# Metaformer layer: the next image's q and k loaded in eight pieces over twelve steps in place of one step

## The chip, the cores and the metric

The kernel runs on one core of one Trainium2 chip. The metric is the device time of one execution in microseconds (us), the median of several runs.

## The reference

The input x is 8 images of 64 x 64 tokens with 256 channels, float32. One layer is computed: attention along rows, then along columns, with a depthwise convolution beside it, and after it a layer of eight experts in which each token goes to one. Cut to what matters:

```python
q = xn @ Wq.T + bq;  k = (xn @ Wk.T + bk) * scaling;  v = xn @ Wv.T + bv   # xn: x normalised
lepe = conv5x5_depthwise(v) + blepe
attn_w = softmax(einsum('bhqnd,bhknd->bhnqk', qr, kr) + mask_w)            # along each row
v1 = einsum('bhnqk,bhknd->bhqnd', attn_w, vr)
attn_h = softmax(einsum('bqwnd,bkwnd->bwnqk', qr, kr) + mask_h)            # along each column
out = einsum('bwnqk,bkwnd->bqwnd', attn_h, v1)
x = x + (out + lepe) @ Wo.T + bo
# then: logits of eight experts, a place in an expert's list for each token,
# relu(tokens @ w1 + b1) @ w2 + b2 times the probability, added to x
```

## The kernel before, in words

The kernel has four stages, one after the other. The first goes over the rows of every image: it makes q, k and v, does the attention along rows, and writes q and k (transposed, as channels x tokens) to the DRAM arrays q_cols and k_cols, and the result v1 to v1_rows. The second is the convolution, one channel after another; its result goes to lepe_rows. The third goes over the columns and is the one that changes. The fourth is the experts' layer.

The column stage has 128 steps, 16 to an image, each for four columns (256 tokens). An image is numbered b from 0 to 7 and a step in it s from 0 to 15. In a step the work of several neighbouring steps is in flight: the scores of step s, the weighted values of step s - 1, the sum with lepe of step s - 2, the product with Wo and the sum with x (x2) of step s - 3, the logits of step s - 5. Each engine has its own written order of a step's parts, and they meet through semaphores that count steps. TensorE (PE) does the products, ScalarE (ACT) the exponentials, VectorE (DVE) the masks, maxima and sums. GpSimd (POOL) copies the four columns of the next step out of the image in SBUF into the small tiles c_q and c_k (L1460) and adds the tile lepe_in (L1468).

The two images in hand lie in the SBUF array big: q_of[b % 2] and k_of[b % 2], each 128 partitions x 2 x 4096 values, 4 MB. They are filled by load_image, which SyncE (SP) issues. SP issues all other transfers of this stage as well, on one queue and in the order of its program. In step s these are:

- x_r for step s - 2 (L545) and the two halves of lepe_in for step s - 1 (L556);
- in step 3 alone, load_image(b + 1): two transfers of 4 MB, with 16 KB in a row of each partition and channel half (L516);
- the two halves of out for step s - 3 (L571), for which SP waits until x2 is there;
- the two halves of the logits for step s - 5 (L577); in step 6 also the logits of the image before, back from DRAM (L530);
- v1_in for step s + 1 (L522).

The tiles x_r, lepe_in, v1_in, x2_st and lg_st have two buffers, so that the logits of a step (DVE, L1061) can be written when the store of the logits two steps before has landed, and SP can load lepe_in when the sum two steps before is done. POOL waits in step 15 of an image until the next image has landed (qk_load), and then copies its first four columns. Image 0 is loaded ahead of the stage, when the third quarter of the convolution has been stored; behind it on the queue come v1_in of step 0 and sixteen stores of lepe of 512 KB each (L503).

Of the kernel before, what the change touches and what calls it, by code (L numbers as in the profile page):

```python
# [36 lines left out]
T_RING = 4  # L37
RUN = 8
RUNS = 3


class Step:
# [35 lines left out]
def need(eng, sem, count):  # L78

    if not isinstance(count, int) or count > 0:  # L80
        eng.wait_ge(sem, count)
# [30 lines left out]
def metaformer_kernel(nc, x, mask_h, mask_w, wqT, bq, wkT, bk, wvT, bv, bands, blepe, woT, bo,  # L112
# [4 lines left out]
    IMG_TOK = H * W  # L117
    KC = C // P
# [37 lines left out]
    with ExitStack() as ctx:  # L156
# [3 lines left out]
        def sem(name):  # L160
            return ctx.enter_context(nc.semaphore(name))
# [36 lines left out]
        with ExitStack() as attention:  # L198
# [41 lines left out]
            with ExitStack() as conv_only:  # L240
                band = conv_only.enter_context(nc.sbuf_tensor("band", [P, T_RING, GROUP, BLOCKS * P], F32))

                v_run = conv_only.enter_context(nc.sbuf_tensor("v_run", [P, RUNS, RUN, SPOTS], F32))

# [80 lines left out]
        qk_load = [sem(f"qk_load{n}") for n in range(2)]  # L325
# [52 lines left out]
        def token_rows(dram, q):  # L378

            return dram[bass.ds(q.index * ST, ST), :].rearrange("(t p) c -> p t c", p=P)  # L380
# [13 lines left out]
        def tokens_cols(dram, q, s2):  # L394

            img = dram[bass.ds(q.b * IMG_TOK, IMG_TOK), :].rearrange("(h w) c -> h w c", w=W)
            cols = img[:, bass.ds(q.s * LINES, LINES), :].rearrange("h (t s2) c -> h t s2 c", s2=2)
            return cols[:, :, s2, :]
# [3 lines left out]
        def _(sp):  # L402
# [108 lines left out]
                sp.dma_start(big[:, k], v_t[k]).then_inc(v_back, 16)  # L511
            store_slice(2)

            def load_image(b):
                for dst, src in ((q_of[b % 2], q_t), (k_of[b % 2], k_t)):
                    sp.dma_start(dst.rearrange("p (c n) -> p c n", c=KC),  # L516
                                 src[:, :, b * IMG_TOK:(b + 1) * IMG_TOK].rearrange("c p n -> p c n")
                                 ).then_inc(qk_load[b % 2], 16)

            def load_v1(q):  # L520
                need(sp, o_ready, LAST + q.index - 1)
# [10 lines left out]

            sp.wait_ge(lepe_first[2], 16 * 2)
            sp.wait_ge(lepe_stored[2], 16 * 2 * (IMGS - 1))
            load_image(0)
            sp.wait_ge(conv_ready, C // 2)
            load_v1(Step(0, 0))
            store_slice(3)

            def by_columns(s):  # L540
                q = s.plus(-2)
                if q.valid:

                    need(sp, x2_ready, q.index - 1)
                    sp.dma_start(x_r[:, q.par], token_rows(xb_t, q)).then_inc(xr_load[q.par], 16)  # L545
                q = s.plus(-1)
                if q.valid:
                    if q.at(0, 0):
                        for n in range(SLICES):
                            sp.wait_ge(lepe_first[n], 16 * 2)  # L550
                    if q.at(1, 0):
                        for n in range(SLICES):
                            sp.wait_ge(lepe_stored[n], 16 * 2 * (IMGS - 1))
                    need(sp, lepe_added, q.index - 1)
                    for e in range(2):
                        sp.dma_start(lepe_in[64 * e:64 * e + 64, q.par],  # L556
                                     lepe_t[bass.ds(q.index * ST, ST), P * e:P * e + P].rearrange(
                                         "(l h) c -> h l c", h=H)).then_inc(lepe_load[q.par], 16)
                if s.valid and s.s == 3:
                    if s.b == 0:  # L560
                        sp.wait_ge(lepe_stored[3], 16 * 2 * (IMGS - 1))
                        sp.wait_ge(lepe_first[3], 16 * 2)
                    if s.b + 1 < IMGS:

                        need(sp, staged, 2 * STEPS * s.b)
                        load_image(s.b + 1)
                q = s.plus(-3)
                if q.valid:
                    sp.wait_ge(x2_ready, q.index + 1)
                    for s2 in range(2):  # L570
                        sp.dma_start(tokens_cols(out_t, q, s2), x2_st[64 * s2:64 * s2 + 64, q.par]  # L571
                                     ).then_inc(x2_stored[q.par], 16)
                q = s.plus(-5)
                if q.valid:
                    sp.wait_ge(lg_ready, q.index + 1)
                    for s2 in range(2):
                        sp.dma_start(tokens_cols(lg_t, q, s2), lg_st[64 * s2:64 * s2 + 64, q.par]  # L577
                                     ).then_inc(lg_stored[q.par], 16)
                if s.valid and s.b > 0 and s.s == LOGITS_BACK:
                    load_logits(s.b - 1)  # L580
                q = s.plus(1)
                if q.valid:
                    load_v1(q)
# [11 lines left out]
        def _(pe):  # L595
# [109 lines left out]
            for ch in range(C):  # L705
# [5 lines left out]
                if ch % 2 == 0:  # L711
                    need(pe, conv_done, ch // 2 - len(ps_c) + 1)
                bank = ps_c[ch // 2 % len(ps_c)][:, SPOTS * (ch % 2):SPOTS * (ch % 2) + SPOTS].rearrange(
                    "p (b r) -> p b r", b=IMGS)
                v_ch = v_run[:, ch // RUN % RUNS, ch % RUN, :].rearrange("p (b r) -> p b r", b=IMGS)

# [120 lines left out]
        def _(act):  # L837
# [74 lines left out]
            for g in range(C // RUN):  # L912
                k, at = g // runs_a_slice, g % runs_a_slice
                load_bands(2 * g + 1)
                if k >= 2 and at == 0:
                    act.wait_ge(v_back, 16 * (k - 1))

                need(act, conv_ready, (RUN // 2) * (g - RUNS + 1))
                nc.scalar.activation(v_run[:, g % RUNS],
                                     big[:, k % 2, :, RUN * at:RUN * at + RUN].rearrange("p n c -> p c n"), ACT.Copy  # L920
# [446 lines left out]
        def _(pool):  # L1367
# [81 lines left out]
            def by_columns(s):  # L1449
                q = s.plus(-4)  # L1450
                if q.valid:
                    inverse_deviation(q.par, TT, stat2, q.index, 1e-5, eps2, rstd2)
                q = s.plus(1)
                if q.valid:

                    need(pool, qk_load[q.b % 2], 32 * (q.b // 2 + 1))
                    need(pool, s_ready, LAST + q.index - 1)
                    cols = slice(q.s * LINES, q.s * LINES + LINES)
                    for dst, src in ((c_q, q_of), (c_k, k_of)):
                        nc.gpsimd.tensor_copy(  # L1460
                            dst[:, q.par].rearrange("p c (w h) -> p c w h", h=H),
                            src[q.b % 2].rearrange("p (c h w) -> p c w h", c=KC, w=W)[:, :, cols, :]
                        ).then_inc(staged, 1)
                q = s.plus(-2)
                if q.valid:
                    need(pool, o_done, LAST + q.index + 1)
                    need(pool, lepe_load[q.par], 32 * (q.turn + 1))
                    nc.gpsimd.tensor_tensor(o2[:, q.par], o2[:, q.par], lepe_in[:, q.par], ALU.add  # L1468
                                            ).then_inc(lepe_added, 1)
                at = s.index - STEPS - SCATTER_FIRST  # L1470
                if at >= 0:
                    i, first = at // STEPS, at % STEPS * SCATTER_EACH
                    if first == 0:
                        pool.wait_ge(r_slots_ready, i + 1)
                    if first < RT:
                        scatter_tokens(first, min(SCATTER_EACH, RT - first))
                        if first + SCATTER_EACH >= RT:
                            slots_written(i)
# [142 lines left out]
```

## Time and profile before

| | |
|---|---|
| median of 3 runs | 4749.78 us (4748.46 to 4751.4) |
| the profiled execution | 4760.86 us |
| its span, first to last instruction | 4759.1 us |
| mean granted TensorE clock | 0.941 of full speed |
| PE busy | 4093.4 us (86%) |
| DVE busy | 3188.1 us (67%) |
| ACT busy | 2601.0 us (55%) |
| POOL busy | 2171.5 us (46%) |
| transfers of q_cols and k_cols into big | 8 and 8, 4096 KB each |

An engine's busy time is the sum of its instructions' times; the share is that of the span. The stages differ, so a share of the whole span doesn't tell what limits one of them. The profile is of one execution, whose times are all measured from its first instruction.

### The profile page before, as it was taken

How to read it: one execution, taken by the hardware profiler on the slowest of the kernel's cores; microseconds unless marked ns; L12 is line 12 of the kernel's file. 1: busy time of each engine (PE TensorE's matmuls, PEld its weight loads, DVE VectorE, ACT ScalarE, POOL GpSimd, SP SyncE). 2: the span in 40 equal slices, each digit the busy share in tenths (PEclk: the TensorE clock that was granted, in tenths of full speed). 3: DMA queues.
4: the chain of work that ended last, by engine and by line, in shares of the span. 5: the costliest groups of instructions: out<-in, count | busy, mean ns of one | idle time of the engine just before them, and what ended most of it. 6: DMA issues, size and time to landing. Idle time of an engine off the chain costs nothing.

```text
span 4759.1 us, 140278 instructions
## 1 busy us (share of the span) xinstructions
PE 4093.4 (86%) x55380; PEld 3738.4 (79%) x55380; DVE 3188.1 (67%) x6028; ACT 2601.0 (55%) x6569; POOL 2171.5 (46%) x2266
## 2 busy tenths in 40 slices
PE   6989888989798868787778881899999999999996
PEld 6888877878787757677767781888888898988995
DVE  5777776777543346676667672677777777777775
ACT  4767666767632257666656670444444454544443
POOL 2222222222100035576657677356556565665665
PEclk9999999999899879998889895999999999999998
DMA  6777777777689986545655552032122313132000
GB/s 178 219 203 214 202 200 200 216 202 214 176 185 314 255 213 206 173 129 183 189 176 144 172 136 101 25 109 96 61 83 76 109 45 113 43 112 104 9 0 1
DMA packets 834068, 688.28 MB, mean 145 GB/s; under 512 B 385464, under 2 KB 790352, under 8 KB 825024
## 3 DMA queue, kind: packets, MB, share of 16 engines
q1 hardware_dynamic: 738656, 510.49, 37.7%
q0 software_dynamic: 60000, 127.81, 8.0%
q10 hardware_dynamic: 34816, 41.95, 3.6%
q8 instruction: 385, 6.31, 0.6%
q14 instruction: 211, 1.73, 0.1%
HBM read 637.40 MB, written 292.67 MB: 195 GB/s over the span
## 4 chain that ended last, share of the span: by engine, by line
PE 67%; issue 10%; DMA 9%; DVE 6%; POOL 5%; SPq 2%; ACT 1%; DVEq 0%; POOLq 0%; ACTq 0%
PE ps_t L826 12%; PE ps_s L809 12%; PE ps_p L685 8%; PE ps_s L618 5%; PE ps_t L630 5%; PE ps_t L642 5%; PE ps_p L692 4%; PE ps_p L751 4%; PE ps_p L719 3%; DMA tok_g<-slot_table,slots_of 3%; DMA gate_logits<-lg_st 2%; PE ps_p L650 2%; PE ps_s L719 2%; PE ps_t L719 2%; PE ps_p L764 1%
## 5 line engine op out<-in xcount | busy, mean ns | idle before, releaser
L826 PE MATMUL ps_t<-w2x,h_high 128*128 128x256 f32 x4544 | 846.6, 288 | 30.8 <-DVE h_low L1313 30.8
L826 PEld LDWEIGHTS ps_t<-w2x,h_high 128*128 128x128 f32 x4544 | 719.6, 194 | 43.3 <-DVE h_low L1313 36.9
L826 PE MATMUL ps_t<-w2x,h_low 128*128 128x256 f32 x2272 | 647.3, 285 | 0.0
L968 ACT ACTIVATE h_raw<-ps_s,w1x 128x512 f32<-128x512 f32 x568 | 392.1, 690 | 450.4 <-PE ps_s L809 434.3
L809 PE MATMUL ps_s<-fT_high,w1x 128*128 128x512 f32 x2272 | 618.6, 394 | 6.8 <-DMA w1x<-w_halves,weights_of 2.9
L1313 DVE TENSOR_TENSOR h_low<-h_raw,h_high 128x512 fp32r<-128x512 f32 x568 | 383.2, 687 | 337.6 <-ACT h_high L971 337.6
L849 ACT ACTIVATE r_ex<-r_sc,r_max 128x64 f32<-128x64 f32 x2048 | 504.3, 335 | 79.7 <-DVE r_max L1042 79.7
L849 ACT ACTIVATE c_ex<-c_sc,c_max 128x64 f32<-128x64 f32 x2048 | 501.7, 335 | 33.5 <-DVE c_max L1042 32.2
L809 PEld LDWEIGHTS ps_s<-fT_high,w1x 128*128 128x128 f32 x2272 | 422.5, 188 | 101.4 <-issue 8.4
L1506 POOL DMA_INDIRECT xg<-out,tok_g x300 | 316.4, 1055 | 404.6 <-DVE yo L1301 218.2
L1430 POOL TENSOR_TENSOR xb_st<-x_in,bo_sb 128x512 f32<-128x512 f32 x128 | 167.2, 1307 | 683.7 <-DMA x_in<-in_x 683.7
L826 PEld LDWEIGHTS ps_t<-w2x,h_low 128*128 128x128 f32 x2272 | 439.5, 193 | 0.0
L957 ACT ACTIVATE fT_high<-ps_p 128x512 fp32r<-128x512 f32 x144 | 78.4, 597 | 536.8 <-PE ps_p L791 536.8
L971 ACT ACTIVATE h_high<-h_raw 128x512 fp32r<-128x512 f32 x568 | 359.1, 632 | 18.0
L809 PE MATMUL ps_s<-fT_low,w1x 128*128 128x512 f32 x1136 | 356.1, 395 | 0.0
L1553 POOL DMA_INDIRECT out<-yo,tok_s x284 | 288.8, 1017 | 86.5 <-issue 86.5
L1460 POOL COPY c_q<-big 128x512 f32<-128x512 f32 x128 | 138.7, 1084 | 377.9 <-issue 376.3
L1415 POOL DMA_INDIRECT slot_table<-r_pair,r_slot_i x256 | 260.0, 1015 | 72.8 <-issue 70.2
L856 ACT ACTIVATE r_exT<-ps_t 128x1024 f32<-128x1024 f32 x128 | 131.1, 1024 | 265.0 <-PE ps_t L630 265.0
L751 PE MATMUL ps_p<-wo_sb,oT_sb 128*128 128x256 f32 x1024 | 261.2, 400 | 11.7 <-issue 11.2
L1406 POOL TENSOR_SCALAR veps<-mv 128x2 f32<-128x2 f32 x256 | 60.8, 237 | 439.5 <-DVE mv L1071 420.4
L809 PEld LDWEIGHTS ps_s<-fT_low,w1x 128*128 128x128 f32 x1136 | 213.7, 188 | 49.4
(188 smaller groups left out, 9467.6 us busy)
## 6 DMA issues: line engine op xcount, KB each, us to landing
band<-in_bands ACTq DMA_DIRECT2D x128, 320.0 KB, 5.8
v_rows<-v_st SPq DMA_DIRECT2D x256, 132.0 KB, 3.5
v_in<-v_rows SPq DMA_DIRECT2D x128, 264.0 KB
x_in<-in_x SPq DMA_DIRECT2D x128, 256.0 KB, 3.8
xb_rows<-xb_st SPq DMA_DIRECT2D x256, 128.0 KB, 3.5
q_cols<-r_q SPq DMA_DIRECT2D x128, 256.0 KB, 3.0
k_cols<-r_k SPq DMA_DIRECT2D x128, 256.0 KB, 3.6
lepe_rows<-big SPq DMA_DIRECT2D x64, 512.0 KB, 10.1
```

The source lines that it names most:

```text
L685: last = nc.tensor.matmul(ps_p[bank][:, ST * m:ST * m + ST], wt[part][:, c, P * m:P * m + P], x_[:, c, :], start=(k + m == 0), stop=(k == ...
L719: last = nc.tensor.matmul(bank[:, :, to], band[:, g % T_RING, ch % GROUP, P * (BLOCKS - 1 - blk):P * (BLOCKS - blk)], v_ch[:, :, of], star ...
L751: last = nc.tensor.matmul(ps_p[1][:, C * t:C * t + C], oT_sb[:, e, P * t:P * t + P], wo_sb[:, e, :], start=(e == 0), stop=(e == 1))
L809: last = nc.tensor.matmul(ps_s[:, f % 2, :], w1_hl[par][w_][:, c, P * f:P * f + P], x_[:, c, :], start=(k == 0), stop=(k == 3 * KC - 1))
L826: last = nc.tensor.matmul(ps_t[:, C * i:C * i + C], x_[:, f, rows], w2_hl[par][w_][:, f, :], start=(k == 0), stop=(k == 3 * FB - 1))
L849: last = nc.scalar.activation(ex[:, line, :], sc[:, line, :], ACT.Exp, bias=mx[:, line:line + 1])
L968: nc.scalar.activation(h_raw[:, f, :], ps_s[:, f % 2, :], ACT.Relu, bias=b1_sb[par][:, f:f + 1]).then_inc(relu_done, 1)
L971: nc.scalar.activation(h_high[:, f, :], h_raw[:, f, :], ACT.Copy).then_inc(h_high_done, 1)
L1313: nc.vector.tensor_tensor(h_low[:, f, :], h_raw[:, f, :], h_high[:, f, :].bitcast(F32), ALU.subtract).then_inc(h_low_done, 1)
L1415: nc.gpsimd.indirect_dma_start(out=slot_t, out_offset=bass.IndirectOffsetOnAxis(ap=r_slot_i[:, t:t + 1], axis=0), in_=r_pair[:, t, :], in_ ...
L1506: nc.gpsimd.indirect_dma_start(out=xg[n % RING][:, i, :], out_offset=None, in_=out_t, in_offset=bass.IndirectOffsetOnAxis(ap=tok_g[:, n % ...
L1553: nc.gpsimd.indirect_dma_start(out=out_t, out_offset=bass.IndirectOffsetOnAxis(ap=tok_s[:, par, i:i + 1], axis=0), in_=yo[par][:, i, :], i ...
```

## The change

load_image takes a piece number and a number of pieces, and loads 512 of the image's 4096 tokens of q and of k: two transfers of 512 KB, with 2 KB in a row of each partition and channel half. SP issues one piece in each of steps 2, 3, 5, 6, 8, 9, 11 and 12 of an image for the next image, at the place in the step where both whole transfers stood in step 3. Image 0 is loaded in eight pieces one behind the other. The semaphore qk_load counts 8 times as many transfers. In image 0 the wait until all of lepe has been stored, which stands ahead of the load, comes in step 2 for the first time and not in step 3.

```diff
--- before.py
+++ after.py
@@ -37,6 +37,9 @@
 T_RING = 4
 RUN = 8
 RUNS = 3
+
+PIECE_STEPS = (2, 3, 5, 6, 8, 9, 11, 12)
+PIECES = len(PIECE_STEPS)
 
 
 class Step:
@@ -511,11 +514,13 @@
                 sp.dma_start(big[:, k], v_t[k]).then_inc(v_back, 16)
             store_slice(2)
 
-            def load_image(b):
+            def load_image(b, piece, pieces):
+
+                n = IMG_TOK // pieces
                 for dst, src in ((q_of[b % 2], q_t), (k_of[b % 2], k_t)):
-                    sp.dma_start(dst.rearrange("p (c n) -> p c n", c=KC),
-                                 src[:, :, b * IMG_TOK:(b + 1) * IMG_TOK].rearrange("c p n -> p c n")
-                                 ).then_inc(qk_load[b % 2], 16)
+                    sp.dma_start(dst.rearrange("p (c n) -> p c n", c=KC)[:, :, n * piece:n * piece + n],
+                                 src[:, :, b * IMG_TOK + n * piece:b * IMG_TOK + n * piece + n].rearrange(
+                                     "c p n -> p c n")).then_inc(qk_load[b % 2], 16)
 
             def load_v1(q):
                 need(sp, o_ready, LAST + q.index - 1)
@@ -532,7 +537,8 @@
 
             sp.wait_ge(lepe_first[2], 16 * 2)
             sp.wait_ge(lepe_stored[2], 16 * 2 * (IMGS - 1))
-            load_image(0)
+            for piece in range(PIECES):
+                load_image(0, piece, PIECES)
             sp.wait_ge(conv_ready, C // 2)
             load_v1(Step(0, 0))
             store_slice(3)
@@ -556,14 +562,14 @@
                         sp.dma_start(lepe_in[64 * e:64 * e + 64, q.par],
                                      lepe_t[bass.ds(q.index * ST, ST), P * e:P * e + P].rearrange(
                                          "(l h) c -> h l c", h=H)).then_inc(lepe_load[q.par], 16)
-                if s.valid and s.s == 3:
+                if s.valid and s.s in PIECE_STEPS:
                     if s.b == 0:
                         sp.wait_ge(lepe_stored[3], 16 * 2 * (IMGS - 1))
                         sp.wait_ge(lepe_first[3], 16 * 2)
                     if s.b + 1 < IMGS:
 
                         need(sp, staged, 2 * STEPS * s.b)
-                        load_image(s.b + 1)
+                        load_image(s.b + 1, PIECE_STEPS.index(s.s), PIECES)
                 q = s.plus(-3)
                 if q.valid:
                     sp.wait_ge(x2_ready, q.index + 1)
@@ -1453,7 +1459,7 @@
                 q = s.plus(1)
                 if q.valid:
 
-                    need(pool, qk_load[q.b % 2], 32 * (q.b // 2 + 1))
+                    need(pool, qk_load[q.b % 2], 32 * PIECES * (q.b // 2 + 1))
                     need(pool, s_ready, LAST + q.index - 1)
                     cols = slice(q.s * LINES, q.s * LINES + LINES)
                     for dst, src in ((c_q, q_of), (c_k, k_of)):
```

## Rows read from the trace of the kernel before

**Rows 1.** Window of the column stage: PE, PEld, DVE, ACT, POOL busy; clock; DMA; GB/s

```profile
...
1650.00:2850.00 1200.00, 942.52 (x20275) 869.80 (x20276) 793.03 (x1701) 755.83 (x2415) 749.42 (x827) 0.89 0.60 174
...
```

**Rows 2.** The chain that ended last, in order of time: start, length, what

```profile
...
1848.64 22.13 DMA gate_logits<-lg_st
...
```

**Rows 3.** Who waited for whom in the column stage: total us, times, longest

```profile
...
POOL o L1468 <- DMA lepe_in<-lepe_rows: 148.4, 10, 42.7
...
DVE lg_st L1061 <- DMA gate_logits<-lg_st: 79.1, 6, 13.8
...
```

**Rows 4.** Timeline around the load in image 1: start, length, engine, line

```profile
...
1845.31 0.60 SPq L516 DMA_DIRECT2D big<-q_cols  x1
1845.96 0.47 SPq L516 DMA_DIRECT2D big<-k_cols  x1
...
1847.95 1.30 SPq L577 DMA_DIRECT2D gate_logits<-lg_st  x2
...
1849.93 8.41 SPq L545 DMA_DIRECT2D x_r<-xb_rows  x1
1858.39 8.12 SPq L556 DMA_DIRECT2D lepe_in<-lepe_rows  x2
...
1870.91 0.36 DVE L1061 SCALAR_TENSOR_TENSOR lg_st<-ps_p,rstd,gb_sb 128x8 f32<-128x8 f32 x2 [12.69 <-DMA gate_logits<-lg_st]
...
1873.46 1.27 POOL L1468 TENSOR_TENSOR o<-o,lepe_in 128x512 f32<-128x512 f32 x1 [15.92 <-DMA lepe_in<-lepe_rows]
```

**Rows 5.** Timeline, DVE's mask sum, once a step: images 1, 6, 7

```profile
...
1842.38 1.23 DVE L1035 TENSOR_TENSOR c_sc<-ps_s,masks 128x1024 f32<-128x1024 f32 x1 [1.39 <-PE ps_s L618]
...
1855.74 1.22 DVE L1035 TENSOR_TENSOR c_sc<-ps_s,masks 128x1024 f32<-128x1024 f32 x1
...
1877.20 1.23 DVE L1035 TENSOR_TENSOR c_sc<-ps_s,masks 128x1024 f32<-128x1024 f32 x1 [0.63 <-PE ps_s L618]
...
1884.47 1.22 DVE L1035 TENSOR_TENSOR c_sc<-ps_s,masks 128x1024 f32<-128x1024 f32 x1
...
2605.91 1.23 DVE L1035 TENSOR_TENSOR c_sc<-ps_s,masks 128x1024 f32<-128x1024 f32 x1 [0.29 <-PE ps_s L618]
...
2649.13 1.22 DVE L1035 TENSOR_TENSOR c_sc<-ps_s,masks 128x1024 f32<-128x1024 f32 x1
...
2748.38 1.22 DVE L1035 TENSOR_TENSOR c_sc<-ps_s,masks 128x1024 f32<-128x1024 f32 x1
...
2777.51 1.22 DVE L1035 TENSOR_TENSOR c_sc<-ps_s,masks 128x1024 f32<-128x1024 f32 x1
...
```

**Rows 6.** Windows: loads of images 0 and 1, a quiet stretch, within a load

```profile
1636.00:1657.00 21.00, 11.34 (x54) 9.86 (x52) 5.15 (x5) 0.00 (x0) 0.00 (x0) 0.82 0.98 399
...
1714.00:1745.00 31.00, 24.05 (x469) 22.12 (x468) 15.99 (x33) 17.31 (x56) 10.50 (x14) 0.78 1.00 356
...
1820.00:1845.00 25.00, 22.96 (x501) 21.57 (x501) 19.64 (x41) 19.69 (x60) 15.90 (x18) 1.00 0.58 154
...
1855.00:1860.00 5.00, 3.50 (x60) 3.16 (x50) 3.19 (x4) 4.27 (x13) 2.54 (x3) 1.00 0.99 419
...
1865.00:1870.00 5.00, 0.00 (x0) 0.00 (x0) 0.00 (x0) 0.00 (x0) 0.00 (x0) 0.50 1.00 337
...
```

**Rows 7.** Packets of the quiet stretch from 1820 to 1845 us

```profile
DMA packets 5862, 3.86 MB, mean 154 GB/s; under 512 B 1481, under 2 KB 5855, under 8 KB 5855
```

**Rows 8.** Timeline, SP's issues of one quiet step and the next step's first

```profile
...
1803.09 1.27 SPq L571 DMA_DIRECT2D out<-x_st  x2
...
1807.13 1.26 SPq L556 DMA_DIRECT2D lepe_in<-lepe_rows  x2
1809.75 2.02 SPq L571 DMA_DIRECT2D out<-x_st  x2
...
```

**Rows 9.** Timeline, POOL's sum that takes that lepe_in

```profile
...
1813.91 1.29 POOL L1468 TENSOR_TENSOR o<-o,lepe_in 128x512 f32<-128x512 f32 x1
...
```

**Rows 10.** DMA issues by line: count, KB each, median us to landing

```profile
...
q_cols<-r_q SPq DMA_DIRECT2D x128, 256.0 KB, 3.0
...
```

## The prediction

> **What bounds the kernel now.** I read the windows by stage first, then the chain that ended last, then the waits and the timeline of the stage that the diff touches. In the column stage no engine is full: of 1200 us PE is busy 943, DVE 793, ACT 756 and POOL 749, and the 16 DMA engines 0.60 of the time [rows 1]. So waits set its length, and the question is which.
>
> The chain names one that lasts long and comes back: it passes through a store of the logits that takes 22.13 us to land, and through a store of that kind in five of the six images 1 to 6, in the sixth through SP's own queue; one of them stands here [rows 2]. The waits agree: POOL waited 148.4 us for lepe_in, ten times, and DVE 79.1 us for stores of the logits, six times [rows 3]. The timeline shows why. SP issues the two transfers of 4 MB within 1.1 us. The logits' store behind them lands late, the issue of x_r then takes 8.41 us instead of the 0.47 that it takes in a quiet step, lepe_in takes 8.12, and DVE waits 12.69 us and POOL 15.92 [rows 4]. During this the DMA engines are full (0.99 to 1.00) and PE stands still, its clock granted at 0.50 of full speed, the 1.2 GHz level [rows 6]. Transfers that are small, and that the step needs, stand behind 8.4 MB that nobody needs for another ten steps.
>
> **What the stall costs.** DVE adds the mask once a step, so its L1035 is a clock of the steps [rows 5]. In image 1, steps 3 and 4 take 13.36 us together, 6.68 each, and step 5 takes 21.46. Steps 3 to 6 take 42.09 us in image 1 and 43.22 in image 6; over the six images with a load (first and last stand in the rows) they sum to 260.5. Image 7 has no load, and the same steps take 29.13 us. The gain has two measures. By image 7 it is 260.5 - 6 x 29.13 = 85.7 us; by the quiet steps of image 1 it is 260.5 - 24 x 6.68 = 100.2. Image 7 is written out behind PE's loop, where the others run in it, and no row says which measure is nearer; I take the middle, **93**.
>
> Image 0 loads image 1 too, within 1714 to 1745. There DMA is full and the clock is 0.78 on the mean, after a long wait that the change leaves alone, and PE is idle 31 - 24.05 = 7 us [rows 6]. The gain lies between 0 and 7; I take **4**, the middle rounded up.
>
> **What is added.** An image is now 16 transfers of 512 KB in place of two of 4 MB, so 14 more issues for each of eight images, 112 in all, and two issues in each of 56 steps. Three costs are to be weighed.
>
> First, the DMA engines' time. In the load 16 KB rows move at 419 GB/s [rows 6]. 2 KB rows are not in this stage. The quiet stretch moves packets of 658 bytes on the mean (3.86 MB in 5862) [rows 7] at 154 GB/s with a share of 0.58, which is 266 GB/s at full share [rows 6]. A piece of q and k, 1.05 MB, so takes between 2.5 and 3.9 us. If each packet has a fixed price beside its bytes, the two rates give it: on one engine 39.6 ns against 25.1, so some 14.5 ns; 2 KB then take 78 + 14.5 ns, about 354 GB/s, and a piece 3.0 us. A quiet step has 0.58 x 6.68 = 3.9 us of DMA work. Three steps with two pieces have 11.6 + 6.0 = 17.6 us, at worst 19.4, in 20.0. They fit, so the cost is nothing as long as SP issues in time.
>
> Second, SP's queue. A quiet step's issues run from 1803.09 to 1808.39, 5.3 us, and the next begin at 1809.75 [rows 8], when x2 is there; the piece's issues fill 1.12 us [rows 4], and its place is in this gap of 1.36. They just fit. But of the six such bursts between 1803 and 1845, the first of which stands in the rows, some are longer, up to 6.9, and the mean is 6.1. With a piece it is 7.3 in a step of 6.7: late by 0.6 in a piece's step, and earlier by 0.6 in the next quiet one. Queued behind a late piece are out, the logits, v1_in, x_r and lepe_in of the next step, and the tightest is lepe_in: its issue ends at 1808.39, POOL takes it at 1813.91 [rows 9], and 256 KB of q_cols in 1 KB rows land in 3.0 us [rows 10], so about 2.5 us are spare. The cost of a piece's step lies between 0 (the slack hides it) and 0.6 us (all shows). Three steps need 3 x 6.1 + 2 x 1.12 = 20.5 us of SP in 20.0, so 0.25 a piece shows if SP sets the pace: 56 x 0.25 = **14 us** is what I take, of 0 to 34.
>
> Third, image 0. It moves 8.39 MB at 399 GB/s in 21 us ahead of the stage [rows 6], with PE idle behind it. At 354 GB/s it takes 23.7, at 266 GB/s 31.5: between 0 and 10.5 more, I take **3**. SP's sixteen issues, about 9 us, fit in these 21 us.
>
> The earlier wait in image 0, in step 2, is priced at nothing: SP came to it in step 3 and issued at once, and the stores that it waits for were issued before step 0. The last piece is issued in step 12 and POOL wants it in step 15, so some 20 us cover its landing.
>
> **Sum.** 4760.9 - 93 - 4 + 14 + 3 = 4680.9 for the profiled execution. It is 11.1 us above the median of the runs, so the forecast for that is **4670 us**, with a range of its own of 4655 to 4690.
>
> **The rivals.**
>
> *The pieces cost nothing.* SP's lateness stays in the slack and the gain is the larger measure: 4749.8 - 100 - 7 = 4643. For it speaks that in steps without a load hardly anyone waits for a DMA [rows 3]; against it the burst's mean.
>
> *SP's queue becomes the bound.* All of 0.6 us shows in each piece's step, the gain is the smaller measure, and image 0 has its worst: 4749.8 - 86 + 34 + 10 = 4708. For it speaks the gap of 1.36 us, against it the spare 2.5 us of lepe_in.
>
> *Each transfer's fixed time is paid one after another (slower).* 256 KB land in 3.0 us [rows 10], of which the bytes are 0.6 at 419 GB/s; the other 2.4 would be engines' time. A piece is then 2 x (1.25 + 2.4) = 7.3 us of DMA, three steps need 11.6 + 14.6 = 26.2 in 20.0, 3.1 us for each of 56 pieces or 174, and image 0 takes 16 x 3.65 = 58 us, 37 more: 4749.8 - 97 + 174 + 37 = 4864. It decides from 5.9 us of DMA a piece on, where each piece eats the 1.7 us that it saves. Against it: a quiet step issues eight transfers, 8 x 2.4 = 19 us of such fixed time in 6.7, so it overlaps. The Trainium skill's page "DMA: Bandwidth & Descriptors" speaks for it: in "Bandwidth" it asks for transfers of 1 MiB or more, and in "Anatomy of one DMA — SWDGE (gpsimd) path" it fits 2.0 us plus bytes at 436 GB/s, an estimate of 3.2 us for 512 KB. By that sum, as an estimate from the page, the time would be about 4806 us; the trace's eight transfers a step don't agree that it is paid in turn.
>
> *The stall has another cause and stays.* Then 4750. Against it: image 7, with no load, has no such step.
>
> **Chances.** Forecast 0.50, nothing paid 0.20, SP the bound 0.20, fixed time in turn 0.06, no effect 0.04. The range leaves out the last two and goes from just under the second to just over the third: 4640 to 4712. Within 0.2% (9.5 us), about what a measurement of this kernel can tell from no change, lies only the fourth rival: faster 0.90, same 0.04, slower 0.06.
>
> **What would show it.** Right: no store of the logits of 22 us in the chain, POOL's wait for lepe_in down from 148 us to the 50 or so of image 0's start, step 5 of images 1 to 6 at 6.7 to 7.5 us, x_r issued in about 0.5 us, DMA at 0.8 to 0.95 in the pieces' steps, SP's pair at about 1.1 us. Wrong: new short waits of POOL or DVE for lepe_in or x_r in steps 3, 6 and 9, SP's issues without gaps, a landing of a piece far above 5 us, or image 0's load well beyond 24 us.

## The result, and the profile after

The changed kernel takes 4711.65 us (median of 5 runs, 4698.59 to 4718.52); the kernel before took 4749.78 in the runs beside it (5 runs, 4740.35 to 4756.71). The ratio is 0.9918, with an interval of 0.9897 to 0.9939: 0.8% faster, 38 us. The forecast was 4670, 80 us. The sign is right, and the time lies at the very top of the range, where the rival stood in which SP's queue is the bound. So the questions are whether the stall was worth what was forecast, and what kept back the other 42 us.

**The stall has gone.** The waits of the column stage, image 0's start included, in the changed kernel (engine, line and tile, what was waited for: us in total, times, longest):

```profile
PE ps_s L624 <- issue: 92.9, 45, 15.8
...
POOL o L1474 <- DMA lepe_in<-lepe_rows: 43.6, 3, 43.2
...
POOL veps L1412 <- DMA slot_table<-r_pair,r_slot_i: 28.9, 6, 5.5
...
DVE lg_st L1067 <- DMA gate_logits<-lg_st: 4.0, 1, 4.0
```

POOL's wait for lepe_in falls from 148.4 us to 43.6, of which 43.2 is image 0's start, and DVE's wait for the stores of the logits from 79.1 to 4.0 [rows 3]. The chain has no store of the logits any more [rows 2]. The starts of DVE's mask sum in image 1 answer to [rows 5]: the step with the stall, which took 21.46 us, takes 8.83, but the one behind it takes 8.06.

```profile
1848.48 1.23 DVE L1041 TENSOR_TENSOR c_sc<-ps_s,masks 128x1024 f32<-128x1024 f32 x1
...
1855.13 1.22 DVE L1041 TENSOR_TENSOR c_sc<-ps_s,masks 128x1024 f32<-128x1024 f32 x1
...
1863.96 1.23 DVE L1041 TENSOR_TENSOR c_sc<-ps_s,masks 128x1024 f32<-128x1024 f32 x1 [2.06 <-PE ps_s L624]
...
1872.02 1.22 DVE L1041 TENSOR_TENSOR c_sc<-ps_s,masks 128x1024 f32<-128x1024 f32 x1
```

**Something else has come.** Two of these waits have grown: PE's in the dense scores, for "issue", that is for nothing that the profile shows, and POOL's for the scatters into slot_table. The same lines of the kernel before:

```profile
PE ps_s L618 <- issue: 70.3, 39, 12.7
...
POOL veps L1406 <- DMA slot_table<-r_pair,r_slot_i: 13.0, 6, 3.1
```

PE's row holds the start of the stage and the end of each image (step 15) as well, and most of its growth comes without any load too (86.2 us in e1 below). What tells the kernels apart are PE's waits for "issue" in images 1 to 6 with step 15 left out, in whatever line they stand: 33.8 us before, 49.1 in the changed kernel, 27.1 in e1.

How one such wait looks, in step 2 of image 2, on SP's queue and then on PE (start, duration, line, operation, and in brackets the idle time before it):

```profile
1976.48 0.47 SPq L551 DMA_DIRECT2D x_r<-xb_rows  x1
1976.99 1.26 SPq L562 DMA_DIRECT2D lepe_in<-lepe_rows  x2
1978.30 0.60 SPq L521 DMA_DIRECT2D big<-q_cols  x1
1978.94 0.47 SPq L521 DMA_DIRECT2D big<-k_cols  x1
1980.12 2.32 SPq L577 DMA_DIRECT2D out<-x_st  x2
```

```profile
1976.60 1.04 PE L636 MATMUL ps_t<-ident,c_ex 128*128 128x128 f32 x8
1977.47 1.89 PE L757 MATMUL ps_p<-wo_sb,oT_sb 128*128 128x256 f32 x8
...
1981.23 0.68 PE L624 MATMUL ps_s<-c_k,c_q 32*64 32x64 f32 x28
1983.46 1.33 PE L624 MATMUL ps_s<-c_k,c_q 32*64 32x64 f32 x36 [1.55 <-issue]
...
1986.48 1.92 PE L636 MATMUL ps_t<-ident,c_ex 128*128 128x128 f32 x8
1988.18 2.50 PE L757 MATMUL ps_p<-wo_sb,oT_sb 128*128 128x256 f32 x8
```

SP's queue is not held up: x_r's issue takes 0.47 us where it took 8.41 [rows 4], and the piece's two issues take 1.1 and sit in the gap ahead of out. PE stops after 28 of the 64 matmuls of a batch whose operands are all there. Behind that wait its matmuls are slow: eight of L636 take 1.92 us instead of 1.04. The windows say that this is the clock (columns: window, its length, busy us of PE, of its weight loads, of DVE, ACT and POOL, then PE's granted clock, the DMA share and GB/s); the last two rows are images 1 to 6 as a whole and image 0's load:

```profile
1975.00:1983.00 8.00, 6.21 (x124) 5.80 (x124) 5.70 (x13) 5.95 (x19) 6.67 (x8) 0.97 0.81 237
1983.40:1991.00 7.60, 7.54 (x66) 7.05 (x66) 2.99 (x5) 3.77 (x10) 4.17 (x4) 0.60 0.83 247
1992.00:1999.00 7.00, 7.00 (x196) 6.63 (x192) 5.91 (x15) 5.74 (x20) 5.86 (x7) 1.00 0.57 153
...
1818.00:2676.00 858.00, 730.36 (x15397) 676.26 (x15388) 606.04 (x1328) 578.57 (x1832) 586.89 (x649) 0.89 0.64 182
1636.00:1657.00 21.00, 9.03 (x43) 7.78 (x41) 4.12 (x4) 0.00 (x0) 0.00 (x0) 0.79 1.04 383
```

The clock is granted at 0.60 of full speed on the mean for 7.6 us after the wait, so mostly at its 1.2 GHz level, and is full again at 1992. The table below has all steps: the distance of two of DVE's mask sums, the mean over images 1 to 6. Behind the pieces' steps 2, 5, 9 and 12, or in them, the changed kernel is longer than the experiment in which images 2 to 7 are not loaded.

| step | 0 | 1 | 2 | 3 | 4 | 5 | 6 | 7 | 8 | 9 | 10 | 11 | 12 | 13 | 14 | 15 |
|---|---|---|---|---|---|---|---|---|---|---|---|---|---|---|---|---|
| before | 8.0 | 7.0 | 8.8 | 6.7 | 6.8 | 22.1 | 7.8 | 7.3 | 6.9 | 9.8 | 10.2 | 8.4 | 11.8 | 8.2 | 7.1 | 14.1 |
| after | 7.8 | 6.9 | 9.5 | 8.0 | 7.1 | 8.4 | 7.9 | 7.5 | 6.9 | 11.4 | 11.4 | 8.3 | 12.4 | 8.8 | 6.9 | 13.8 |
| no loads (e1) | 7.8 | 7.0 | 8.6 | 6.9 | 7.0 | 8.2 | 6.9 | 7.1 | 6.8 | 9.8 | 10.2 | 8.5 | 11.8 | 8.2 | 7.2 | 13.7 |
| behind waits (e10) | 8.0 | 7.0 | 8.4 | 6.7 | 6.8 | 8.5 | 6.8 | 7.3 | 6.7 | 10.2 | 10.6 | 8.0 | 11.8 | 8.1 | 7.2 | 13.2 |

### The profile page after: what moved, and what is told of

Its sections match the earlier page's. It is cut to its first block, busy times and chain, and to the rows that moved or that the text cites. A ratio compares the mean times of both kernels' runs of the same rounds, so it can differ in the third digit from the quotient of the medians.

```text
span 4709.9 us, 140397 instructions
## 1 busy us (share of the span) xinstructions
PE 4108.1 (87%) x55380; PEld 3754.6 (80%) x55380; DVE 3178.0 (67%) x6028; ACT 2607.5 (55%) x6569; POOL 2169.9 (46%) x2266
## 4 chain that ended last, share of the span: by engine, by line
PE 68%; issue 10%; DMA 6%; POOL 6%; DVE 5%; SPq 3%; ACT 1%; DVEq 0%; POOLq 0%; ACTq 0%
PE ps_t L832 12%; PE ps_s L815 12%; PE ps_p L691 8%; PE ps_s L624 6%; PE ps_t L636 5%; PE ps_t L648 5%; PE ps_p L757 4%; PE ps_p L698 4%; DMA tok_g<-slot_table,slots_of 3%; PE ps_p L725 2%; SPq L506 2%; PE ps_p L656 2%; POOL slot_table L1421 1%; PE ps_p L770 1%; PE ps_p L741 1%
## 5 line engine op out<-in xcount | busy, mean ns | idle before, releaser
L862 ACT ACTIVATE r_exT<-ps_t 128x1024 f32<-128x1024 f32 x128 | 131.1, 1024 | 262.7 <-PE ps_t L636 262.7
L624 PE MATMUL ps_s<-c_k,c_q 32*64 32x64 f32 x8192 | 184.7, 233 | 104.7 <-issue 92.9
```

The costliest lines, as they stand in the source:

```text
L624: last = nc.tensor.matmul(ps_s[64 * e:64 * e + 64, i, col:col + 64], q[rows, c, line], k[rows, c, line], start=True, stop=True)
```

## The experiments

Theories at the start: the pieces' bytes cost time, by their collision with something that PE needs; SP's 14 more issues an image cost time, as the prediction had it; the piece of step 12 delays the scatters. Diffs are against the changed kernel. Ratios are to the kernel before in runs beside it on the same chip; the medians come from several chips. Image 0 keeps its steps for the load of image 1 wherever LATER_STEPS stands.

| run | median us (lowest to highest) | ratio, interval |
|---|---|---|
| e11, as changed | 4708.87 (4706.37 to 4716.43) | 0.9919, 0.9901 to 0.9937 |
| e1, no loads | 4659.56 (4648.92 to 4667.79) | 0.9822, 0.9802 to 0.9842 |
| e2, an eighth of the bytes | 4660.13 (4648.42 to 4678.64) | 0.9830, 0.9806 to 0.9854 |
| e3, other steps | 4686.47 (4684.17 to 4693.69) | 0.9883, 0.9866 to 0.9901 |
| e4, other steps, none after 10 | 4685.27 (4671.72 to 4706.90) | 0.9888, 0.9862 to 0.9913 |
| e6, one transfer in a step | 4700.77 (4686.13 to 4715.98) | 0.9909, 0.9887 to 0.9930 |
| e7, double at 2, 5, 9, 12 | 4701.99 (4684.59 to 4720.49) | 0.9914, 0.9887 to 0.9941 |
| e8, double at 3, 6, 10, 13 | 4691.16 (4679.60 to 4697.62) | 0.9883, 0.9865 to 0.9900 |
| e10, behind the waits | 4676.61 (4663.37 to 4683.41) | 0.9855, 0.9831 to 0.9878 |
| e5, code moved by 1024 | 4763.60 (4748.63 to 4782.97) | 1.0039, 1.0023 to 1.0056 |
| e9, code moved by 512 | 4710.52 (4702.27 to 4723.56) | 0.9924, 0.9902 to 0.9945 |
| e12, code moved by 128 | 4670.08 (4661.65 to 4687.74) | 0.9849, 0.9827 to 0.9871 |
| e13, code moved by 64 | 4688.95 (4682.67 to 4698.25) | 0.9889, 0.9870 to 0.9907 |
| e14, moved by 128 and placed | 4674.54 (4669.30 to 4682.72) | 0.9845, 0.9831 to 0.9859 |
| e15, moved by 128, no loads | 4660.14 (4651.61 to 4668.38) | 0.9818, 0.9799 to 0.9837 |

**e1_no_loads: what do the pieces cost?**

```
-                    if s.b + 1 < IMGS:
+                    if s.b == 0:
...
-                    need(pool, qk_load[q.b % 2], 32 * PIECES * (q.b // 2 + 1))
+                    need(pool, qk_load[q.b % 2], 32 * PIECES)
```

> Images 2 to 7 are not loaded at all (image 1 is, in pieces; the later ones reuse what lies in the buffers, so the output is not the reference's). Every theory: this is what the pieces cost as a whole, some 4655 to 4680 us against 4712 with them. If it stays above 4700, the loss against the forecast does not come from the pieces. Theory A (the pieces delay the fetches of PE's code, whose waits stand at fixed places in steps 2, 5, 9 and 12): the waits of PE for issue outside step 15, 63 us with the pieces, fall to some 25 to 35 us.

4659.56 us: without the pieces of images 2 to 7 the kernel is 49 us faster than the changed one in e11 (52 against its first runs), about 50 for 48 pieces, 1 us each. The column stage is 1087.1 us from the first mask sum to the last, against 1136.4 in the changed kernel and 1185.6 before. So the loads in one step cost 98.5 us there, and the stall makes up most of that. PE's row of waits:

```profile
PE ps_s L624 <- issue: 86.2, 47, 15.8
```

Images 1 to 6, the window that answers to the changed kernel's:

```profile
1817.00:2629.00 812.00, 700.61 (x15383) 646.90 (x15382) 611.35 (x1327) 574.07 (x1830) 586.92 (x647) 0.94 0.49 131
```

The changed kernel needs 46 us more there. PE is busy 29.8 longer with the same matmuls, at a mean clock of 0.89 against 0.94, and idle the other 16.2. The place that was shown above, without loads:

```profile
1977.02 0.68 PE L624 MATMUL ps_s<-c_k,c_q 32*64 32x64 f32 x28
1978.69 0.80 PE L624 MATMUL ps_s<-c_k,c_q 32*64 32x64 f32 x36 [1.00 <-issue]
...
1980.35 1.04 PE L636 MATMUL ps_t<-ident,c_ex 128*128 128x128 f32 x8
1981.22 1.89 PE L757 MATMUL ps_p<-wo_sb,oT_sb 128*128 128x256 f32 x8
```

```profile
1978.69:1986.00 7.31, 7.30 (x196) 6.94 (x196) 5.26 (x12) 5.66 (x19) 5.62 (x7) 1.00 0.56 147
```

The wait is there too, after the same 28 matmuls. It is 0.55 us shorter, and the window behind it has the full clock, 1.00.

**e2_thin: the issues or the bytes?**

```
+                    rows = slice(0, P if b < 2 else 16)
-                    sp.dma_start(dst.rearrange("p (c n) -> p c n", c=KC)[:, :, n * piece:n * piece + n],
+                    sp.dma_start(dst.rearrange("p (c n) -> p c n", c=KC)[rows, :, n * piece:n * piece + n],
...
```

> All sixteen issues of an image stay at their places, but for images 2 to 7 each moves 16 of the 128 partitions, an eighth of the bytes (the output is not the reference's). Theory A, bytes in the DMA engines: within 10 us of the kernel without loads. Theory B, SP's issues come too late: about 4712 us, as with the whole pieces.

4660.13 us, the time without any load: all of SP's issues together cost nothing that shows. What costs is what the transfers move. An eighth of the partitions has an eighth of the bytes and an eighth of the packets of 2 KB, so this run doesn't part the one from the other, and no run moves the pieces in longer packets.

**e3_between and e4_between_early: does the step matter?**

```
+LATER_STEPS = (1, 3, 4, 6, 8, 10, 11, 13)     # e3
+LATER_STEPS = (0, 1, 3, 4, 6, 7, 8, 10)       # e4
...
+                steps = LATER_STEPS if s.b else PIECE_STEPS
+                if s.valid and s.s in steps:
```

> For images 2 to 7 the pieces are issued in steps 1, 3, 4, 6, 8, 10, 11 and 13, so in none of the steps 2, 5, 9 and 12 in which PE waits for its code. Theory A: 4685 to 4700 us, with shorter waits of PE for issue in steps 5, 9 and 12. Theory B: about 4712, the number of issues and their crowding are the same. Theory C (the pieces of steps 11 and 12 delay the landing of the slot table's scatters, for which POOL and then DVE wait in step 12): about 4712, a piece still stands at 11 and 13.

> For images 2 to 7 the pieces are issued in steps 0, 1, 3, 4, 6, 7, 8 and 10: in none of the steps 2, 5, 9, 12 and none after 10. Theory A: as with the pieces in 1 to 13, 4685 to 4700 us. Theory C: 10 to 25 us faster than with those, and the wait for the slot table's scatters in step 12 down from 6 to 3 us. Theory B: about 4712.

4686.47 and 4685.27: the same pieces in other steps save some 25 us, half of their cost. In both, POOL's wait for slot_table is back near that of before (14.3 and 14.8 us, against 28.9 in the changed kernel and 13.0 before), and some 25 us of cost remain. That wait is a part at most, but it is a part that stays open: the chain of the changed kernel passes through the landing of these scatters once in each of images 2 to 6, for 5.5 to 6.3 us, and the chains of before, e1 and e3 in none of them. The first of the five (start, length, what):

```profile
2069.57 6.14 DMA slot_table<-r_pair,r_slot_i
```

Steps 12 and 13, where the wait stands, hold 7 of the 46 us that images 1 to 6 lose against e1, and 12 of the 25 that e3 gets back. PE's own waits, which were to be shorter in e3, sum to 45.9 us there, hardly less than 49.1; its mean clock in images 1 to 6 is 0.93 against 0.89.

**e5_code_shifted: are PE's waits tied to the code?** PE waits in the same places of an image, with its operands there. The page of the changed kernel has a queue that could be meant (packets, MB, share of 16 engines):

```profile
q8 instruction: 385, 6.31, 0.6%
```

That is 16.4 KB a packet ("instruction" is the profile's name for the kind). If PE's code comes in such packets, work put ahead of the stage must move the waits.

```
+            for _ in range(256):
+                nc.tensor.matmul(ps_p[1][:, 0:E], ident[:, :], gw_sb[:, 0, :], start=True, stop=True)
```

> The pieces stay in steps 2, 3, 5, 6, 8, 9, 11 and 12, but 256 small matmuls stand in PE's program ahead of the column stage (their result is overwritten; they cost PE some 10 to 25 us, mostly within its wait for the first scores). They move all code behind them by about 1.6 steps. Theory A (PE waits for its code at fixed places of the code): the waits of PE for issue leave steps 2, 5, 9 and 12 and stand some one and a half steps earlier, near 0 to 1, 3 to 4, 7 and 10 to 11; fewer of them meet a piece, so 4685 to 4705 us. Theory D (the waits belong to what a step does, such as the routing in steps 7 to 12, not to where its code lies): they stay in 2, 5, 9 and 12 and the time at 4710 to 4725.

A miss by either theory: the time is above both, and the waits did not move. The added matmuls are float32, so each is two loads and two matmuls, 1024 instructions in all, and PE's clock was at 0.50 there (start, us, and the count of matmuls last):

```profile
1642.56 106.87 PE L732 MATMUL ps_p<-gw_sb,ident 128*128 128x8 f32 x512 [1.10 <-DVE big L1198]
```

They took 106.87 us, the time is 4763.60, and the waits stayed at 2.9, 5.9, 9.9 and 12.7 steps into an image. The 1024 instructions came with four packets more on that queue:

```profile
q8 instruction: 389, 6.37, 0.6%
```

**e9_half_shift: half as much**

```
+            for _ in range(128):
+                nc.tensor.matmul(ps_p[1][:, 0:E], ident[:, :], gw_sb[:, 0, :], start=True, stop=True)
```

> As the code-shift run, but with 128 small matmuls in place of 256: the trace shows a matmul of this type as two passes with a load of weights each, so 256 of them are 1024 instructions, and those left PE's waits for issue where they were. Now 512 instructions stand ahead. Theory A (the waits belong to places of the code, which come back every 1024 instructions): the waits of the images' steps, at 2.9, 5.9, 9.9 and 12.7 steps into an image with the changed kernel, move by about 1.6 steps, to near 1.3, 4.3, 8.3 and 11.1. The pieces of 8 and 11 meet them, those of 2 and 5 don't: 4690 to 4710 us. Theory D (the waits belong to what a step does): they stay, and the time is 4710 or more.

The waits stayed (2.89, 5.92, 9.89, 12.69), and the time is 4710.52, that of the changed kernel; the 52 us of added work vanish in image 0's wait for lepe_in, which falls from 43.6 us to 0.9. The queue has two packets more than in the changed kernel:

```profile
q8 instruction: 387, 6.34, 0.6%
```

So this queue carries PE's code, 256 instructions in a packet by both runs. A move by 512 instructions or by 1024 leaves the waits where they were: either they have nothing to do with the code, or their period divides 512, as 256 does.

**e12_shift_128 and e13_shift_64: a move by less than a packet.** With 32 and 16 in the loop it is 128 and 64 instructions.

```
+            for _ in range(32):     # e12; 16 in e13
+                nc.tensor.matmul(ps_p[1][:, 0:E], ident[:, :], gw_sb[:, 0, :], start=True, stop=True)
```

> Pieces as in the changed kernel; 32 small matmuls, 128 instructions, stand ahead of PE's column stage. In the changed kernel PE's waits for issue are 256 or 1024 instructions apart by the counts in the trace (from a transpose of step 9 to the 31st score of step 10 there are 248, and from the 29th score of step 3 to the 48th of step 6 three steps and 38), and code comes in packets of 16 KB, 256 instructions. Both shifts tried so far, 1024 and 512, are multiples of 256 and could not move them. Theory A, as it is now: 128 instructions move the boundaries by half a packet, and by the count of some 329 instructions a step the waits go to the scores of PE's steps 1, 4, 5, 8, 11 and 12 (near 0.9, 4.0, 4.9, 7.9, 11.0 and 11.9 steps into an image); only those at 4.0 and 11.9 follow a piece closely, so 4680 to 4700 us. Theory D, the waits belong to what a step does: they stay at 2.9, 5.9, 9.9 and 12.7, and 4705 to 4720 us.

> The same with 16 small matmuls, 64 instructions. Theory A: the waits go to the scores of PE's steps 2, 5, 6, 9, 12 and 13 (near 1.9, 5.0, 5.9, 8.9, 12.0 and 12.9 steps into an image), of which those at 5.9, 8.9, 12.0 and 12.9 follow a piece: 4695 to 4715 us. Theory D: they stay.

The waits moved as expected: in e12 to 0.9, 3.94, 4.88, 7.92, 10.7 and 11.87, in e13 to 1.9, 4.93, 5.8, 8.1, 8.9, 11.9 and 12.7, the last two places of each list in some of the images only, and 8.1 not foreseen. The dense scores shown above, those of step 2 of image 2, run whole in e12 (the first row), and the wait stands in the next step's, after 55 of 64:

```profile
1972.73 1.23 PE L624 MATMUL ps_s<-c_k,c_q 32*64 32x64 f32 x64
...
1979.46 1.12 PE L624 MATMUL ps_s<-c_k,c_q 32*64 32x64 f32 x55
1982.09 0.35 PE L624 MATMUL ps_s<-c_k,c_q 32*64 32x64 f32 x9 [1.51 <-issue]
```

So these waits belong to fixed places of PE's code. The slow clock does not follow each of them, however: this one of 1.51 us, with a piece issued just ahead of it as there, has full clock behind it.

```profile
1982.10:1989.40 7.30, 6.38 (x124) 5.88 (x124) 5.71 (x12) 5.92 (x19) 5.61 (x7) 1.00 0.78 221
```

**What the traces add: each wait ends behind a packet of code.** The packets of q8 stand in every kept trace. In the place shown of the changed kernel one begins at 1980.91, and in e1 at 1976.32; windows of 0.2 us around these starts (1980.8 to 1981.0, 1976.2 to 1976.4) show each as a share of 16 engines for 0.2 us, 1.14 us and 1.06 us of time:

```profile
q8 instruction: 1, 0.02, 35.6%
q8 instruction: 1, 0.02, 33.1%
```

PE goes on 1.42 us after the first has landed and 1.31 us after the second. It is so everywhere. In images 1 to 6 ahead of step 15, all 34 of PE's waits for "issue" of 0.3 us or more end 1.1 to 1.6 us after such a landing in the changed kernel, all 29 in e1 1.2 to 1.7 us, and all 36 in e12, where they stand in other places, 1.2 to 1.7 us; there are 136 packets in these 858 us, one in 6.3. So PE waits for its code. A packet's own time is the same with the pieces and without (1.16 and 1.17 us on the mean over these waits), and so is what follows it (1.42 and 1.41). What differs is its start, 1.14 us ahead of PE's stop with the pieces and 1.69 without: that is the whole growth of the mean wait, from 0.88 to 1.44 us. In e10, with the pieces behind the waits, it is 1.63.

The times were lower than expected, 4670.08 and 4688.95 where 4680 to 4700 and 4695 to 4715 stood: not one transfer was moved, and up to 39 us of the pieces' 49 went.

**e15_shift_no_loads: is the move worth something by itself?** The edits of e12 and e1 together.

```
-                    if s.b + 1 < IMGS:
+                    if s.b == 0:
...
+            for _ in range(32):
```

> Code moved by 128 instructions, and images 2 to 7 not loaded (the output is not the reference's). It parts what the shift gives by itself from what it spares the pieces. If the shift only spares the pieces: 4655 to 4665 us, as without loads and without a shift (4660). If PE's own waits and its jump back at the end of an image are shorter behind the shift (the step at an image's end took 11.0 us in place of 13.9): 4635 to 4650, and the pieces then still cost 20 to 35 us of the 4670.

4660.14, the time of e1. Without loads the move is worth nothing; what it saves is a cost of the pieces, which falls to 10 us.

**e10_behind_waits: pieces just behind the waits**

```
+LATER_STEPS = (0, 3, 4, 6, 7, 10, 11, 13)
```

> For images 2 to 7 single pieces in steps 0, 3, 4, 6, 7, 10, 11 and 13: none in 2, 5, 9 and 12 and none in the steps 1 and 8 just ahead of a wait. If place and burst decide together, as the double pieces in 3, 6, 10 and 13 suggest (PE's waits as without loads, but new waits for lepe_in): 4668 to 4683 us, PE's waits for issue outside step 15 at 27 to 35 us, and no wait for lepe_in. If the bytes cost wherever they are moved: 4685 as with the two other placements between the waits.

4676.61, inside what was expected. PE's waits for "issue" in images 1 to 6, step 15 left out, sum to 31.5 us, against 49.1 in the changed kernel and 27.1 without loads. The window of images 1 to 6 in e10:

```profile
1817.00:2629.00 812.00, 696.21 (x15384) 641.86 (x15382) 612.79 (x1327) 574.44 (x1830) 587.15 (x648) 0.94 0.67 193
```

With all the bytes moved, images 1 to 6 take the 812 us that they take without loads in e1, at the same mean clock. This profiled execution is e10's fastest (4663.37), 13 us under its median, so by the medians some 17 us of the pieces' cost are left of 50.

**e6, e7 and e8: how much in one step**

```
+LATER_STEPS = tuple((t,) for t in range(6)) + ((6, 7),) + tuple((t,) for t in range(8, 13)) + ((13, 14),) + ((15,),)     # e6, the transfers of each step
...
+                    for j in LATER_STEPS[s.s]:
+                        load_image(s.b + 1, j // 2, PIECES, (j % 2,))
...
+LATER_STEPS = (2, 5, 9, 12)        # e7, two pieces in each
+LATER_STEPS = (3, 6, 10, 13)       # e8, two pieces in each
```

> For images 2 to 7 the sixteen transfers are issued one in a step, q and k in turn, in steps 0 to 13 (two in 6 and 12), so that a step has half a burst. If the size of a burst decides: 4670 to 4685 us, faster than whole pieces between the waits. If only the place decides (Theory A): the waits in 2, 5, 9 and 12 meet a transfer again, 4690 to 4710.

> For images 2 to 7 two pieces, 2.1 MB in four transfers, in each of steps 2, 5, 9 and 12, where PE waits for issue. Theory A: slower than the single pieces, 4715 to 4750 us. Theory E (only the bytes count, wherever they are moved): the same as with double pieces in 3, 6, 10 and 13.

> For images 2 to 7 two pieces, 2.1 MB in four transfers, in each of steps 3, 6, 10 and 13, just behind PE's waits for issue. Theory A: 4670 to 4700 us, at least 25 us faster than the same bursts in 2, 5, 9 and 12. Theory E: no difference between the two. If 2.1 MB are too long for the spare time of lepe_in, POOL waits for lepe_in again, by 1 to 4 us each time.

e6, one transfer in almost every step, gives 4700.77, between the changed kernel and e3: smaller bursts in the wrong steps still cost. e7 is a miss: with all the bytes in the steps with the waits it was to be slower than the changed kernel, and at 4701.99 is not. e8 gives 4691.16, inside its range, but it was to be 25 us faster than e7 and is 11, with intervals that overlap; that the place decides isn't shown by these two. Its waits for "issue" are at the level without loads (26.2 us), so the bytes are clear of them; but a burst of 2.1 MB brings back a small stall, with waits in 13 places:

```profile
POOL o L1478 <- DMA lepe_in<-lepe_rows: 62.4, 13, 43.2
...
DVE r_mx L1095 <- DMA rl<-gate_logits: 21.2, 7, 4.5
```

**e14_shift_and_behind: move the code and place the pieces behind its waits**

```
+LATER_STEPS = (1, 2, 5, 6, 8, 9, 12, 13)     # and the 32 matmuls of e12
```

> Code moved by 128 instructions as before, and for images 2 to 7 the pieces in steps 1, 2, 5, 6, 8, 9, 12 and 13, behind the places at which PE's waits then stand (0.9, 3.9, 4.9, 7.9, 10.7 and 11.9 steps into an image); only the pieces of steps 3 and 11 have moved. Theory A: 4655 to 4668 us, the fastest kernel with all its loads. If the gain of the shifted code has nothing to do with where the pieces stand: 4670 as with the shift alone.

4674.54, no faster than e12 and 7 us above the top of what was expected: a miss, near the 4670 of the other theory, though PE's waits fall from 42.7 us in e12 to 33.2. Step 12 takes 13.2 us (11.9 in e12, 11.0 in e15): a piece now stands in it, where the scatters must land. Their wait, 24.0 us in e12, in e14:

```profile
POOL veps L1416 <- DMA slot_table<-r_pair,r_slot_i: 32.1, 6, 7.1
```

**e11_as_changed** is the changed kernel again, as a yardstick on the chip of e9 and e10.

> The changed kernel once more, on the chip of the two others, as their yardstick: 4700 to 4720 us by every theory.

4708.87: the changed kernel's time holds on another chip.

## Where the prediction was right, and which step failed

**The stall and its size: right.** The forecast's terms without the pieces are 4760.9 - 93 - 4 + 3 = 4666.9, or 4656 with the 11 us for the median. Without loads the kernel takes 4659.6. The 22 us stores have left the chain, x_r's issue is 0.47 us, and POOL's wait is image 0's alone. Step 5 comes to 8.4 us instead of the 6.7 to 7.5 foreseen; 8.2 of that stand without loads as well, so it is PE's wait in that step (1.24 us on the mean in e1), which had stood within the stall. Of the two measures, steps 3 to 6 agree with image 7's: they sum to 173.3 us without loads, 87.2 less than the 260.5 of before, where 85.7 and 100.2 stood. Images 1 to 6 as a whole are 94.4 us shorter, near the middle that was taken.

**Image 0: right.** Its load ran at 383 GB/s against 399 [rows 6]. SP's sixteen issues began 1.7 us earlier, and the first mask sum came 0.8 us later (1662.87 against 1662.12), so the pieces take some 2.4 us more. The term was 3. The gain of 4 us within image 0 came to 2.5 (158.0 us from its first mask sum to that of image 1, now 155.5).

**What failed is the step that says: "They fit, so the cost is nothing as long as SP issues in time".** The pieces do fit, and of the new waits for lepe_in or x_r that were to show the forecast wrong images 1 to 6 have none; the DMA share is 0.81 and 0.83 in the two windows with a piece's traffic, where 0.8 to 0.95 was foreseen. But a share below 1 over three steps does not mean that nobody waits for a transfer inside a step. The 56 pieces had 14 us in the sum, all of it put on SP's queue. 48 of them, those of images 2 to 7, cost about 50, and the issues cost nothing (e2). Who waits is PE, for packets of its own code, which come by DMA as well (e5, e9, e12 and the traces): the wait is there without loads, and with them the packet begins later. Behind many of these waits PE's granted clock is at its lower level, and most of the loss in images 1 to 6, 29.8 us of 46, is the same matmuls taking longer. In the trace of before the same waits stood in plain sight, as PE's waits for "issue" in the same line, 70.3 us (33.8 in images 1 to 6 without step 15, all lines); they were not among the rows read.

**The smaller term**: the 11.1 us by which the profiled execution of before stood above its median were taken off the sum. The profiled execution after stands at its median, so against the profiled sum of 4680.9 the miss is 31 us, and 11 are this step's.

**The rivals.** *SP's queue becomes the bound* gave 4708, almost the time, for a cause that e2 refutes: the agreement of a number is no evidence for a mechanism. *The pieces cost nothing* is what e1 would make of it, 4660 rather than 4643. *Fixed time paid in turn* (4864) is refuted by e2, whose transfers keep their count and their fixed time. The Trainium skill's page "DMA: Bandwidth & Descriptors" asks in "Bandwidth" for transfers of 1 MiB or more; here 16 of 512 KB, placed behind PE's waits, come to 4677 us where two of 4 MB took 4750. *The stall has another cause and stays* is refuted by the waits.

**What stays open.** That the pieces' cost hangs on where they stand against PE's code is shown both ways: by moving the pieces (e10) and by moving the code (e12, with e15 beside it). That PE then waits for a packet of code is shown by the traces. Not shown is what holds back the packet's start when a piece is under way, and whether it is the pieces' bytes or their packets of 2 KB. The sum of PE's waits does not give the time either: e12 has 42.7 us of them and loses 10 us, e2 has 36.0 and loses none, e3 has 45.9 and gets back 25. The clock makes up much of the difference, and that it falls because of the longer waits is read from single places and was not tried by itself: behind the 1.51 us of e12, and behind one of 1.94 us in e1 (image 1, step 5), the clock stayed full. What the scatters' wait costs was not parted from the rest. Why e7 is no slower than the changed kernel is not known. Nor is it shown why e14 doesn't beat e12; step 12 accounts for some 6 x 1.3 = 8 us of it. So placement behind the waits is shown to pay in e10 alone.

**The fastest** with all loads are e12, e14 and e10, within 7 us of each other: 1.5% under the kernel before, where the change gives 0.8%. e10 costs nothing but a tuple.

## What to carry to other kernels

Cutting a big transfer into pieces ends the stall of whatever is queued behind it, and that gain can be read from the trace to within a few us. A DMA share below 1 is not room, though: ask who waits for a transfer within the step, and count PE's waits for "issue" in the trace of before among them. If they stand at the same places in each turn of the loop, try the background transfers behind them, and measure a placement or two (e10 gained by it, e14 did not), since some matmuls more or less ahead of the loop can move those places.

## What the runs showed of the hardware that had not been expected

- PE waited at places fixed in its code, 1.0 us without loads and 1.55 with a piece under way in the place shown. A move of the code by 64 or 128 instructions moved them, one of 512 or 1024 did not.
- 1024 instructions more for PE came with four packets more on the queue q8, 512 with two: 256 instructions in 16.4 KB. PE's waits ended 1.1 to 1.7 us after such a packet had landed (99 of 99 waits in the changed kernel, e1 and e12); the packet began 1.14 us ahead of PE's stop with the pieces and 1.69 us without, and took 1.16 and 1.17 us.
- 32 small matmuls ahead of the stage, 12.6 us of work, made the kernel 39 us faster with the pieces and made no difference without them.
- After a wait of 1.55 us PE's granted clock was 0.60 on the mean for 7.6 us; after one of 1.00 us in the same place no slow stretch followed. Length alone does not decide: after 1.51 us in e12 and 1.94 us in e1 the clock stayed at 1.00.
- float32 matmuls of 8 columns took 0.21 us each at a granted clock of 0.50 (106.87 us for 512).
